# Attention and interference stages: the bias products issued among the values, and the first interference operands loaded and split during the last attention pieces

**Profiler page.** One profiled execution on the slowest core, in us unless ns is written; L12 is line 12 of the kernel. 1 busy time (PEld: TensorE's weight loads), 2 busy tenths in 40 slices (PEclk: granted clock), 3 DMA queues, 4 the chain that ended last, 5 costly groups with the idle time before them and its releaser, 6 DMA issues. The chain is left out here.

```text
span 2899.8 us, 31320 instructions
## 1 busy us (share of the span) xinstructions
PE 2657.8 (92%) x11488; PEld 2164.9 (75%) x11488; DVE 2108.2 (73%) x1935; ACT 984.6 (34%) x1244; POOL 1289.8 (44%) x569
## 2 busy tenths in 40 slices
PE   6999999999898998989799999959999689999698
PEld 5888788877676786878678888748887477777576
DVE  6546766798788988586638999978556548888853
ACT  3223322344344444332322222312322233333443
POOL 4012421452646004020027777756666458787810
PEclk9999999999999999999999999969999899999899
DMA  6454744679667897565633333616665643335110
GB/s 247 158 204 139 274 162 160 220 269 340 263 237 299 290 346 289 199 260 195 221 105 90 88 88 88 183 40 176 179 179 148 191 116 91 102 98 155 53 58 1
DMA packets 419516, 507.30 MB, mean 175 GB/s; under 512 B 29970, under 2 KB 301218, under 8 KB 409508
## 3 DMA queue, kind: packets, MB, share of 16 engines
q1 hardware_dynamic: 294052, 377.79, 38.9%
q10 hardware_dynamic: 124256, 127.43, 13.3%
q0 software_dynamic: 1056, 0.08, 0.1%
HBM read 380.93 MB, written 124.26 MB: 174 GB/s over the span
## 5 line engine op out<-in xcount | busy, mean ns | idle before, releaser
L1209 POOL TENSOR_TENSOR qkv_prod<-q,k 128x2048 f32<-128x2048 f32 x64 | 295.9, 4627 | 327.0 <-ACT k L871 236.3
L701 PE MATMUL acc<-moving_hi,enc_w_hi 128*128 128x512 f32 x960 | 385.2, 401 | 55.3 <-DVE enc_w_lo L522 43.6
L964 PE MATMUL qkv_ps<-moving_hi,s_in 128*128 128x512 f32 x1280 | 399.6, 394 | 22.1 <-DMA s_in<-encoded 22.1
L701 PE MATMUL acc<-spare_hi,enc_w_hi 128*128 128x512 f32 x944 | 373.8, 396 | 37.4 <-DVE enc_w_lo L522 36.4
L701 PE MATMUL acc<-moving_lo,enc_w_hi 128*128 128x512 f32 x960 | 380.5, 396 | 0.0
L701 PE MATMUL acc<-moving_hi,enc_w_lo 128*128 128x512 f32 x960 | 379.9, 396 | 0.0
L701 PE MATMUL acc<-spare_hi,enc_w_lo 128*128 128x512 f32 x944 | 371.4, 393 | 0.0
L701 PE MATMUL acc<-spare_lo,enc_w_hi 128*128 128x512 f32 x944 | 371.3, 393 | 0.0
L627 POOL TENSOR_TENSOR op_a<-op_a,op_b 128x1024 f32<-128x1024 f32 x60 | 185.8, 3120 | 370.4 <-DMA op_b<-enc_h 277.1
L512 DVE TENSOR_TENSOR enc_w_a<-enc_w_a,enc_w_kept 128x1024 f32<-128x1024 f32 x170 | 250.4, 1473 | 116.5 <-DMA enc_w_a<-in_w_stream 114.3
L361 ACT ACTIVATE enc_w_hi<-enc_w_a 128x1024 fp32r<-128x1024 f32 x170 | 180.2, 1060 | 401.7 <-DVE enc_w_a L512 276.9
(11 more groups left out here) (289 smaller groups left out, 5117.2 us busy)
## 6 DMA issues: line engine op xcount, KB each, us to landing
enc_w_a<-in_w_stream SPq DMA_DIRECT2D x170, 512.0 KB, 4.1
s_in<-encoded SPq DMA_DIRECT2D x512, 128.0 KB, 2.4
enc_w_kept<-in_w_stream SPq DMA_DIRECT2D x68, 512.0 KB, 5.2
ln_ring<-enc_z SPq DMA_DIRECT2D x128, 256.0 KB, 6.1
attended<-attn_staged ACTq DMA_DIRECT2D x128, 256.0 KB, 2.9
a_in<-attended SPq DMA_DIRECT2D x256, 128.0 KB, 2.2
op_a<-enc_h SPq DMA_DIRECT2D x28, 1024.0 KB, 12.0
op_b<-enc_h SPq DMA_DIRECT2D x20, 1024.0 KB, 14.0
```

The lines of the kernel that those rows point to most:

```text
L701: last = nc.tensor.matmul(bank(step, j), a[:, k, j * P:(j + 1) * P], b[:, k, :], start=q == 0 and k == 0 and i == 0, stop=q == 1 and k == ...
L964: last = nc.tensor.matmul(ps[:, g % BANKS, :], s_in[:, x % RING, c, a, :], weights[w][:, c, :], start=start and i == 0, stop=stop and i == ...
L1209: nc.gpsimd.tensor_tensor(prod[:, e, :, :], q_slot(t, n)[:, e:e + 1, :].broadcast_to([P, N, D]), k[:, t % 2, e, :, :], ALU.mult).then_inc( ...
```

**Starting point.**

- median of 3 runs: 2902.33 us (2898.05 to 2904.96)
- profiled execution: 2901.56 us, span 2899.8 us
- TensorE matmul busy: 2657.8 us, 92%
- VectorE / ScalarE / GpSimd busy: 2108.2 (73%) / 984.6 (34%) / 1289.8 us (44%)
- granted TensorE clock in tenths, 27th of 40 slices (1885 to 1957 us): 6, and 8 or 9 in all other slices

**Reference program.**

```python
vr = heads(sr @ Wv_r.T + bv_r); vi = heads(si @ Wv_i.T + bv_i)
mag = jnp.sqrt(ar ** 2 + ai ** 2 + 1e-08) * HD ** (-0.5)
w = jax.nn.softmax(mag, axis=-1)
out_r = jnp.einsum('bhnm,bhmd->bhnd', w, vr)      # and out_i with vi
attn_r = out_r @ Wo_r.T + bo_r                    # and attn_i
R = einsum('bnd,ned->bne', attn_r, int_Wr) - einsum('bnd,ned->bne', attn_i, int_Wi)
I = einsum('bnd,ned->bne', attn_r, int_Wi) + einsum('bnd,ned->bne', attn_i, int_Wr)
...  # cosines between the N rows, times strength, sum of rows, then the measuring and top layers
```

**Modification.** The bias products move ahead of the last two of the 16 value pieces, and into bank 6, which the outputs use later. Matrices 0 and 1 of the interference weights are loaded over `w_v` after its last use, and are split during the last attention pieces; the first four attended row blocks are loaded into their place over the value input ring. The buffers of both stages are laid out so that these places agree. The rest of the loading order in the next stage changes with it.

```diff
@@ attention, SyncE
+            sp.wait_ge(made, ALL_QK + ALL_V - N)
+            for m in range(2):
+                sp.dma_start(next_raw[m][:, :, :], w_int[m, :, :, :].rearrange("c p o -> p c o")).then_inc(next_w_landed, 16)
+            sp.wait_ge(made, ALL_QK + ALL_V)
+            for u in range(2):
+                sp.wait_ge(sent[u], 32 * VU)
+            for i in range(N):
+                for cc in range(2):
+                    src = dram["attn"][i // 2, 2 * (i % 2) + cc][:, :, 0, 0:P]
+                    sp.dma_start(next_a[:, i, cc, :, :].bitcast(F32), src.rearrange("a p b -> p a b")).then_inc(next_a_landed, 16)
+            sp.wait_ge(next_a_landed, 16 * 2 * N)
@@ attention, ScalarE
+                if x == ALL_V + VU:
+                    act.wait_ge(next_w_landed, 32)
+                    act.wait_ge(v_pooled, VU * (TILES - 1))
+                    for m in range(2):
+                        nc.scalar.activation(next_hi[m][:, :, :], next_raw[m][:, :, :], ACT.Copy).then_inc(next_hi_made, 1)
@@ attention, TensorE
-        ps_b = ps[:, 7, 0:2 * CK].rearrange("p (e c) -> p e c", e=2)
+        ps_b = ps[:, 6, 0:2 * CK].rearrange("p (e c) -> p e c", e=2)
 ...
+                if y == 1:
+                    pe.wait_ge(bias_ready, 1)
 ...
-            for y in range(COPIED):
-                value(y)
-
             def fold_bias(e):
                 pe.wait_ge(w_landed[2 + e], 16)
                 if e == 0:
                     pe.wait_ge(consts_landed, 32)
-                    pe.wait_ge(soft, SOFT0 + SOFT * TILES)
+                    pe.wait_ge(c_made, N * TILES)
 ...
-            fold_bias(0), fold_bias(1)
+            for y in range(COPIED):
+                value(y)
+                if y == COPIED - 3:
+                    fold_bias(0), fold_bias(1)
@@ attention, VectorE
+                if ALL_V + VU < x <= ALL_V + VU + 2:
+                    m = x - (ALL_V + VU + 1)
+                    dve.wait_ge(next_hi_made, m + 1)
+                    nc.vector.tensor_tensor(next_lo[m][:, :, :], next_raw[m][:, :, :], next_hi[m][:, :, :].bitcast(F32), ALU.subtract)
@@ superpose_and_towers, SyncE
-            load_w(0), load_w(1)
-            for i in range(RING):
-                load_a(0, i)
-            for m in range(2, 6):
-                load_w(m)
-            for m in (6, 7):
-
-                sp.wait_ge(w_lo_made, m - 3)
+            load_w(2), load_w(3)
+            for m in range(4, MATS):
+                load_a(0, 2 * m - 4), load_a(0, 2 * m - 3)
+                if m >= 6:
+                    sp.wait_ge(w_lo_made, m - 5)
                 load_w(m)
 ...
-                for i in range(RING if t == 0 else 0, 4 * N):
+                for i in range(3 * RING if t == 0 else 0, 4 * N):
@@ superpose_and_towers, ScalarE
-            split_w(0), split_w(1)
@@ superpose_and_towers, TensorE
-                    if t == 0:
-                        pe.wait_ge(w_lo_made, 2 * n + 2)
+                    if t == 0 and n:
+                        pe.wait_ge(w_lo_made, 2 * n)
@@ superpose_and_towers, VectorE
-            for m in range(MATS):
-                dve.wait_ge(w_hi_made, m + 1)
+            for m in range(2, MATS):
+                dve.wait_ge(w_hi_made, m - 1)
```

More of the change, by code:

```diff
@@ L720, in encoders, with attention @@
     nc.all_engine_barrier()
-def attention(nc, sem, dram, w_proj, bias_rows, v_cols, out_cols, identity, w_hi, w_lo):
+def attention(nc, sem, dram, w_proj, bias_rows, v_cols, out_cols, identity, w_int, w_hi, w_lo, next_hi, next_lo, next_a):
     with ExitStack() as ctx:
@@ L739, in attention @@
         ALL_QK, ALL_V = QK * TILES, VU * TILES
+        k = sb("k", [P, 2, 2, N, D])
+        w_v = sb("w_v", [P, 2, CK, D], F32R)
+        k_mix = sb("k_mix", [P, 2, N, D])
         s_in = sb("s_in", [P, RING, CK, 2, P], F32R)
-        k = sb("k", [P, 2, 2, N, D])
         q = sb("q", [P, QS, 2, D])
-        k_mix = sb("k_mix", [P, 2, N, D])
         prod = sb("qkv_prod", [P, 3, N, D])
-        w_v = sb("w_v", [P, 2, CK, D], F32R)
         w_soft = sb("w_soft", [P, TILES, N * W])
@@ L755, in attention @@
         MAT = CK * D * 4
-        odd = [where["s_in"] - 5 * MAT, where["s_in"] - MAT]
+        odd = [where["k"] - 5 * MAT, where["k"] - MAT]
         v_odd = [at(f"v_odd{e}", [P, N, D], odd[e]) for e in range(2)]
@@ L761, in attention @@
         v_mixed = at("v_mixed", [P, 2, D], where["q"] + 4 * D * 4)
+        next_raw = [at(f"next_raw{m}", [P, CK, D], where["w_v"] + m * MAT) for m in range(2)]
         raw_o = at("raw_o", [P, CK, D], where["b_two"])
@@ L778, in attention @@
         sent = [sem("attn_sent0"), sem("attn_sent1")]
+        next_w_landed, next_hi_made, next_a_landed = sem("next_w_landed"), sem("next_hi_made"), sem("next_a_landed")
         block = ctx.enter_context(nc.Block())
@@ L1224, in _, with superpose_and_towers @@
                                         w.unsqueeze(2).broadcast_to([P, W, HD]), ALU.mult).then_inc(v_pooled, 1)
-def superpose_and_towers(nc, sem, dram, w_int, ids_t, tables, identity, w_tail, w_top2, w_top3, tail_cols, y):
+def superpose_and_towers(nc, sem, dram, w_int, ids_t, tables, identity, w_tail, w_top2, w_top3, tail_cols, y,
+                         int_hi, int_lo, a_in):
     with ExitStack() as ctx:
@@ L1243, in superpose_and_towers @@
         UNITS = TILES * Q
-        w_hi = sb("int_w_hi", [P, MATS, CK, D], F32R)
-        w_lo = sb("int_w_lo", [P, MATS, CK, D], F32R)
-        a_in = sb("a_in", [P, RING, 2, 2, P], F32R)
+        slots = sb("int_w", [P, 2 * MATS, CK, D], F32R)
+        HI, LO = (8, 9, 0, 1, 2, 3, 10, 11), (12, 13, 4, 5, 6, 7, 14, 15)
+        w_hi = int_hi + [slots[:, HI[m], :, :] for m in range(2, MATS)]
+        w_lo = int_lo + [slots[:, LO[m], :, :] for m in range(2, MATS)]
+        sb("a_in_place", [P, RING, 2, 2, P], F32R)
         a_neg = sb("a_neg", [P, 2, 2, P], F32R)
@@ L1262, in superpose_and_towers @@
         BH, MAT = BATCH // 2, CK * D * 4
-        hi_at, lo_at = where["int_w_hi"], where["int_w_lo"]
-        x_at = ((hi_at, lo_at), (where["ri"], where["ri"] + 2 * MAT))
+        hi_at, lo_at = ([where["int_w"] + MAT * slot for slot in table] for table in (HI, LO))
+        x_at = ((hi_at[0], lo_at[0]), (where["ri"], where["ri"] + 2 * MAT))
         x_hi = [at(f"tail_x_hi{h}", [P, 2 * CK, BH], x_at[h][0], F32R) for h in range(2)]
@@ L1268, in superpose_and_towers @@
         post_out = [at(f"post_out{h}", [P, CK, BH], x_at[h][0] + MAT) for h in range(2)]
[L1269 to L1278, removed]
+        tw_hi = at("tail_w_hi", [P, 4, CK, D], hi_at[2], F32R)
+        tw_lo = at("tail_w_lo", [P, 4, CK, D], lo_at[2], F32R)
+        tw_raw = at("tail_w_raw", [P, 4, CK, D], lo_at[2])
+        neg_hi = at("neg_mi_hi", [P, CK, D], lo_at[7], F32R)
+        neg_lo = at("neg_mi_lo", [P, CK, D], where["a_in_place"], F32R)
+        amp = at("amp", [P, 2, CK, BH], hi_at[6], F32R)
+        p_square = at("p_square", [P, 2, BH], hi_at[6])
+        real = at("tail_real", [P, 2, BH], lo_at[6])
+        imag = at("tail_imag", [P, 2, BH], lo_at[6] + MAT // 2)
+        y_sb = at("y_row", [1, 2, BH], lo_at[6] + MAT // 2)
         top_x = at("tail_top_x", [P, 2, CK, BH], where["mag"])
@@ L1288, in superpose_and_towers @@
         ps_t = ctx.enter_context(nc.psum_tensor("sup_ps", [P, CK, P], F32))
-        w_landed = [sem(f"int_w_landed{m}") for m in range(MATS)]
+        w_landed = [None, None] + [sem(f"int_w_landed{m}") for m in range(2, MATS)]
         w_hi_made, w_lo_made = sem("int_w_hi_made"), sem("int_w_lo_made")
@@ L1315, in superpose_and_towers, with landings @@
         stage.append(dots[:, :, :, :].rearrange("p e n w -> p (e n w)")[:, 0:CK * D].rearrange("p (c o) -> p c o", c=CK))
-        PLACE = (0, 1, 2, 3, 4, 5, 2, 3)
         def raw(m):
-            return stage[PLACE[m]]
+            return stage[2 + (m - 2) % 4]
+        def landings(t, n):
+            return 32 * (t * N + n)
         RUNS = ((0, 0, 3), (3, 1, 2), (5, 2, 1))
@@ L1420, in split_w @@
                 act.wait_ge(w_landed[m], 16)
-                nc.scalar.activation(w_hi[:, m, :, :], raw(m), ACT.Copy).then_inc(w_hi_made, 1)
+                nc.scalar.activation(w_hi[m], raw(m), ACT.Copy).then_inc(w_hi_made, 1)
             def negate(t, n, cp):
-                act.wait_ge(a_landed[2 + cp], 32 * (t * N + n + 1))
+                if t or n:
+                    act.wait_ge(a_landed[2 + cp], landings(t, n))
                 if cp:
@@ L1667, in part @@
                     for x, w in ((0, w_hi), (1, w_hi), (0, w_lo)):
-                        last = nc.tensor.matmul(out, a[:, cc, x, :], w[:, m, 2 * cp + cc, :],
+                        last = nc.tensor.matmul(out, a[:, cc, x, :], w[m][:, 2 * cp + cc, :],
                                                 start=first and k == 0, stop=final and k == 5)
@@ L1680, in _ @@
                     for cp in range(2):
-                        pe.wait_ge(a_landed[cp], 32 * (t * N + n + 1))
+                        if t or n:
```

(19 more changed lines are left out.)

**Outcome.** The edit saved 0.94% of the run time.

The changed kernel takes 2872.47 us (median, 2869.26 to 2877.36), the kernel before 2903.19 us in the same comparison. The ratio is 0.9906, 95% interval 0.9894 to 0.9919: 24 to 31 us less (27 by the ratio). The profiled execution took 2870.2 us, span 2868.4 us.

The account below looks back on a forecast made before the run. Nearly every engine waits at two places, before the piece loop and at the interference stage's start: 11 + 21 - 0.5, about 31 us, so 2871 us. Range: both gains in full to half the first and three quarters of the second.

Parts of the forecast that it names:

- The opening: Start of the interference stage: TensorE starts at about 2297 us, tile 0 ends near 2344 to 2346, 20 to 21 us earlier.
- The opening's gain kept to the end: After tile 0: the ScalarE, VectorE and GpSimd chain, 47.7 us a tile, moves as a whole, and the tail with it.
- The bias products, issued ahead of the last two values: Between values and piece loop: VectorE's 13.97 us wait goes, two value pieces and softmax steps come later; 11 us won.
- The added copies and subtractions: Last attention pieces: two copies and two subtractions on engines that mostly wait there, perhaps 0.5 us lost.
- The way to a slower time: Values and piece loop: the products' low clock spreads, 80 us at half clock cost 40 us or more, about 2910 us; slower 0.03.

**Why the prediction came out as it did.**

The main cause of the measured outcome is the opening of the interference stage. From the stage boundary to the copy of tile 0's last rows the kernel before takes 69.2 us and the changed one 48.7: 20.4 us of the 24 to 31 us that the ratio gives. With the products put back where they were, and the rest of the change kept, the kernel was still 22 us faster than before (2876.13 beside 2898.13 us); with the products moved alone and nothing else it was 3.5 to 9.3 us faster (2891.79 beside 2900.08 us).

- **The opening, forecast at 20 to 21 us: TensorE starts with the stage, and the second group of rows no longer waits for its loads.** Right in size and in mechanism. TensorE starts with the stage and not 12.5 us into it, because two matrices are split and four row blocks lie in place; and the second group of rows no longer waits behind matrices. TensorE's waits in the opening (us in total, times, longest), of the kernel before and then of the changed one, say so; `PEq` is the wait at the boundary itself.

```profile
PE ri_ps L1668 <- DVE int_w_lo L1802: 18.4, 1, 18.4
PE ri_ps L1668 <- DMA a_in<-attended: 7.8, 1, 7.8
```

```profile
PE ri_ps L1697 <- PEq L726: 6.5, 1, 6.5
PE ri_ps L1697 <- ACT a_neg L1460: 1.0, 1, 1.0
PE ri_ps L1697 <- DVE int_w L1833: 0.9, 2, 0.8
```

  The runs price the two apart: with only the new loading order the kernel gains 8.2 us in this stretch, with the preload and the old order 13.2 us. The first group of 48 matmuls took 12.8 us where 13 to 14 were forecast, the second 13.2 us where 11 to 12 were.

- **The opening's gain kept to the end.** Right. From tile 0's last copy to the end the kernels take 534.2 us before and 533.6 us after, a difference well within the 2.5 us by which this stretch varies among the seven kernels, and the chain of ScalarE, VectorE and GpSimd keeps its 47.7 us a tile. An engine chain that begins with tile 0's results is moved as a whole by an earlier tile 0.

- **The bias products, issued ahead of the last two values: forecast at 11 us, between "half" and "almost all" of the 13.97 us that VectorE waited for them behind the last softmax weights.** This term was mis-sized: counted from ScalarE's first copy of a value piece, VectorE's first halved piece (its first step of the piece loop that follows) comes 8.3 us earlier with the products moved alone and 6.6 us earlier in the changed kernel, and 4.3 us are left at the stage boundary. The mechanism was named rightly, that two value copies and ScalarE's softmax steps behind them come later by the products' length. The step that failed was the length. TensorE was at the full granted clock when they began, but ran only the first half of them at it: 32 of them in 3.5 us, 109 ns each, the next 32 at about 207 ns each. The sum was 10.0 us, not half of the 13.8 us that they took at the low clock before, and the two values behind them began at the low clock as well. With the products moved alone the copy of piece 14 came 12.2 us later than before and the last softmax weights 5.7 us later (both from the first value copy); those 5.7 us are what the move lost of the wait. The 6.5 us between the two numbers were free, so that products of 7 us would have cost almost nothing; that is an estimate, no run had them. The step from 8.3 to 6.6 us was not in the sum at all: the values ahead of the products came 1.9 us later in the changed kernel, as the point on small losses below tells. The timeline of TensorE and the windows (us, then busy of PE, PEld, DVE, ACT, POOL, the granted clock, DMA) of the changed kernel:

```profile
1876.02 3.63 PE L1050 MATMUL qkv_ps<-v_bias,raw_o 128*128 128x1 f32 x32
1879.51 6.61 PE L1050 MATMUL qkv_ps<-v_bias,k_mix 128*128 128x1 f32 x32
```

```profile
1876.00:1880.00 4.00, 4.00 (x37) 3.98 (x36) 3.91 (x7) 2.40 (x2) 1.83 (x1) 0.99 0.64 183
1880.00:1886.00 6.00, 6.00 (x30) 6.00 (x30) 3.93 (x1) 0.00 (x0) 6.00 (x2) 0.50 0.00 0
1886.00:1891.00 5.00, 5.00 (x15) 3.94 (x15) 0.00 (x0) 0.04 (x1) 1.41 (x1) 0.59 0.02 3
```

- **What the place of the products costs.** With the products behind all 16 values, and no other difference, the first halved piece comes 58.8 us after the first value copy instead of 66.2 (72.8 before), so that 14.0 us are won instead of 6.6, and the kernel took 2862.99 us beside 2900.08 us. The last value copies are then on time and the products run beside the softmax steps. The Trainium skill, Perfetto Trace Analysis, section "Tensor Engine Instruction (MATMUL, LD_WEIGHTS)", says that ScalarE and VectorE are strict first in, first out; the trace agrees: ScalarE's softmax step started 0.5 us after the copy of piece 15, at 1894.2 us, though VectorE had made its input by 1879.0 us, and VectorE stood idle for it for 10.61 us.

- **Two small losses that the sum did not have.** In the changed kernel the stretch from the first value copy to that of piece 13 took 43.2 us, before 41.3, and the stretch from the first halved piece to the 41st mixed one (VectorE's next step on each piece) 232.4 us, before 230.8. Most of the first loss is TensorE at the low granted clock: after the same wait of 4 us for inputs the clock fell sooner and rose later, and the copy of piece 8 is 1.3 us behind. Another 0.6 us came at the copy of piece 11, where TensorE waited for an input load a second time (0.3 us). Windows of the kernel before, then of the changed kernel; 1859 us in the one and 1853 us in the other are the same point of the work:

```profile
1859.00:1861.00 2.00, 1.67 (x6) 1.39 (x7) 2.00 (x3) 0.40 (x1) 2.00 (x1) 0.87 1.21 291
1861.00:1863.00 2.00, 2.00 (x6) 1.52 (x5) 2.00 (x2) 0.00 (x0) 2.00 (x2) 0.50 0.57 137
1863.00:1865.00 2.00, 2.00 (x8) 1.60 (x8) 2.00 (x2) 0.60 (x1) 2.00 (x1) 0.78 0.02 5
```

```profile
1853.00:1855.00 2.00, 1.60 (x4) 1.31 (x5) 2.00 (x3) 0.40 (x1) 2.00 (x1) 0.50 1.21 291
1855.00:1857.00 2.00, 2.00 (x7) 1.52 (x6) 2.00 (x2) 0.00 (x0) 2.00 (x2) 0.50 0.59 143
1857.00:1859.00 2.00, 2.00 (x6) 1.61 (x5) 2.00 (x2) 0.07 (x1) 2.00 (x1) 0.50 0.00 0
1859.00:1861.00 2.00, 2.00 (x9) 1.61 (x9) 2.00 (x2) 0.52 (x1) 2.00 (x1) 0.89 0.41 104
```

  The second loss is a stretch at the low clock of its own: from 32 to 40 us behind the first halved piece the granted clock was 0.79 in the changed kernel and 1.00 in the kernel before, and the 18th to 23rd mixed pieces fall 1.6 us behind and stay so. The first loss showed in all four profiled kernels with the preload's buffer places and in none of the three others, the second only in the three that have the preload and the moved products. Why the clock falls there is not shown; no run had the new places of the buffers alone.

- **The added copies and subtractions, forecast at 0.5 us.** About right: VectorE's last part of the outputs was 11.0 us ahead of the kernel before until the added work and 10.3 us ahead behind it, a loss of 0.7 us. So 6.6 less 1.6 and 0.7 gives the 4.3 us at the boundary.

- **The way to a slower time**, the low clock of the products spreading into the piece loop for 80 us at a cost of 40 us or more, did not happen beyond the 1.6 us above.

- **The total.** The forecast gain of 31 us is at the upper edge of the measured 24 to 31. The stretches from the first value copy on gain 4.3 + 20.4 + 0.6 = 25.3 us in the profiled pair. The other 6.0 us of that pair lie in the encoders, which the change doesn't touch: the same encoder instruction starts at 1390.0 us before and at 1383.7 us after, and the start to the first value copy differs by up to 7.6 us among the runs. So that the forecast time of 2871 us is this near to the measured 2872.47 is in part luck: one term was too large, and the kernel got faster where nothing was forecast. One thing stays open. The medians of the four kernels with the new places of the buffers fell by 2.5 to 5.3 us more than these stretches gain, those of the two others by -1.4 and 0.8 us; whether the places gain something ahead of the values, or chance, is not shown.

**What to carry to other kernels.**

A stage boundary at which every engine waits for first loads is worth what its opening costs until the pacing chain has its first input; price it from the boundary to that input, and look at the order of the first loads as well as at how early they start, since here 8.2 of 20.4 us were the order alone. Work that is taken off one engine's wait belongs where nothing in order stands behind it: ahead of the last two values it held up copies and the softmax and won 6.6 us, and right behind them it ran for free and won 14.0 us, the whole wait. Compare kernels stretch by stretch from a shared event when an untouched stage moves by more than the term in question, as the encoders did here (7.6 us).

**What the runs showed of the hardware.**

The granted clock fell from full to half (2.4 to 1.2 GHz) while TensorE ran matmuls back to back: in the changed kernel it was busy for all 6.00 us of the window 1880 to 1886 us, with products of one column each, and had 0.50 there, after 0.99 in the 4 us ahead. In the kernel with the products behind all values it fell among them too (3.5 us for the first 32, 5.5 us for the next). The Trainium skill, TensorE: Matmul & The Clock Gate, section "What's actually happening", says that the clock gate is set by how busy TensorE has been recently. The busy column of the profile doesn't tell this fall, since that column was full; what would tell it is not shown here.
